# Layer 1's bounced rows on ScalarE's queue, a later adjacency conversion, turned waits and new turn lists in a four-layer kernel

### Which function is being tuned?

```python
# layer 0: keep the upper half of the channels by key, rescale
score = x.mean(rows); key = r ** (1 / score)
sel = key >= sort(key)[C - C // 2]
x = x * (sel & (r < 0.9)) * score.sum() / where(sel, score, 0).sum()
# layer 1: conditioned norm, 16-head attention, projection, norm again
gamma, beta = w @ Wg.T + bg, w @ Wb.T + bb          # one row per sample
h = gamma * ln(x) + beta
h1 = (softmax(q k.T) / 16 @ v) @ Wp.T + bp + x
x = gamma * ln(h1) + beta + h1
# layer 2: linear attention
xn = layer_norm(x); q = softmax(xn @ Wq + bq, channels of a head)
k = softmax(xn @ Wk + bk, rows); y = q @ (k.T @ v)
h = layer_norm(y) * (1 + scale(emb)) + shift(emb)
x = x + gate * (silu(h) @ out_W + out_b)
# layer 3: graph attention over the first 20 rows, two directions d
self_feat = concat(x, q) @ W_self.T + b_self
for d in range(2):
    A = adj if d == 0 else adj.T                    # int32, 11 labels
    cond, vb = A.sum(-1), A @ w_bias + b_bias
    output += gat_attention(self_feat, cond > 0, vb)
return x + relu(self_feat + output)
```

### What does the change do?

SyncE no longer waits for layer 1's rows; ScalarE gets a new stream "d" of two steps that writes them to DRAM and reads them back. On SyncE's queue the row vectors come before the wait for the written rows, and label, adjacency and the last weights come before the query row. The adjacency's conversion stands later in ScalarE's list. All four turn lists are new. In about twenty places two waits that stand together change places (two of them are shown). In layer 2 the key bias is computed by two instructions over both halves, one after the other, in place of one instruction for each half.

```diff
 ORDER = {
-    "act": "iipiiipaa1ai32311302c233133002213212100201i303i23203313212cc202c01313301123020203121131020103012013121220122313000300",
-    "pool": "ii1i320a01a2333a3222i1133120302012311i02301031201001332122002130",
-    "pe": "0h1230213ah12hh103hh1032haah1032a13123302132023303310322132121020121300332032032132112302012303013123010323213103121230120101012102020132210221013300300",
-    "dve": "a023102131a1230a12013a323021032131330222310003213221303132032023213211303230121231200101310321000120120021213030",
+    "act": "ipipiidiada1a31i2i331032233i3001223122101020313c0c32203313212c20201333c011123022003111231020010312301122202231313100000",
+    "pool": "ii1320ia0ia213a3332221132310032020311i12301021001233120213002130",
+    "pe": "h012321301hah123hhh1320haah1230a131023302312032303303122312210212103130032032032132113202013023103123103230213103121231020101012102020122302213011330000",
+    "dve": "a012321310a312a10231a3232000312331310212320003231223103132032032132121303230121230120011313021002011020022131030",
 }
...
             sp.dma_start(side_vec[1], a["side1"]).then_inc(s["ld_side1"], 16)
-            sp.wait_ge(s["p_turned"], 1)
-            sp.dma_start(kept[:, 0:2], side_rows[0:B, 0:2]).then_inc(s["p_kept"], 16)
             sp.dma_start(mask_bd[:], a["mask_bd"]).then_inc(s["ld_mask"], 16)
-            sp.wait_ge(s["p_kept"], 16)
-            spread(sp.dma_start, 0, 2, "p_rows")
             sp.dma_start(rowvec[:], a["rowvec"].rearrange("(o n) -> o n", o=1).to_broadcast([P, len(ROWVECS) * C + 1])
                          ).then_inc(s["ld_row"], 16)
+            sp.wait_ge(s["p_kept"], 16)
             sp.dma_start(w[:, slice(*WEIGHT_LOADS[1])], a["w"][:, slice(*WEIGHT_LOADS[1])]).then_inc(s["ld_w1"], 16)
...
+            sp.dma_start(label[:], a["label"]).then_inc(s["ld_label"], 16)
+            sp.dma_start(adj[:], a["adj"]).then_inc(s["ld_adj"], 16)
+            sp.dma_start(w[:, slice(*WEIGHT_LOADS[2])], a["w"][:, slice(*WEIGHT_LOADS[2])]).then_inc(s["ld_w2"], 16)
             sp.wait_ge(s["p_qrow"], 1)
             sp.dma_start(kept[:, 2:3], side_rows[0:B, 2:3]).then_inc(s["p_kept_q"], 16)
-            sp.dma_start(label[:], a["label"]).then_inc(s["ld_label"], 16)
-            sp.dma_start(adj[:], a["adj"]).then_inc(s["ld_adj"], 16)
             sp.wait_ge(s["p_kept_q"], 16)
             spread(sp.dma_start, 2, 3, "p_rows_q")
-            sp.dma_start(w[:, slice(*WEIGHT_LOADS[2])], a["w"][:, slice(*WEIGHT_LOADS[2])]).then_inc(s["ld_w2"], 16)
...
+            def rows_out():
+
+                yield
+                act.wait_ge(s["p_turned"], 1)
+                act.dma_start(kept[:, 0:2], side_rows[0:B, 0:2]).then_inc(s["p_kept"], 16)
+                yield
+                act.wait_ge(s["p_kept"], 16)
+                spread(act.dma_start, 0, 2, "p_rows")
...
                 yield
+                act.wait_ge(*done("l1_zt", n))
                 act.wait_ge(s["p_gains"], 1)
-                act.wait_ge(*done("l1_zt", n))
                 by_sample(ht[n], X, gain1, bias1, n, range(KC)).then_inc(s["l1_h", n], 1)
...
                 yield
+                pe.wait_ge(*done("l3_sft", n))
                 pe.wait_ge(*done("l3_tm", n))
-                pe.wait_ge(*done("l3_sft", n))
...
                 dve.wait_ge(*done("l2_kmax", n))
-                for k in range(KC):
-                    bias = V("L2bk", k)
-                    i = dve.scalar_tensor_tensor(kb[n][:, k], kmax[n][:, k], bias, bias.to_broadcast([P, TB]), ALU.subtract, ALU.add)
-                i.then_inc(s["l2_kb", n], 1)
+                bias = bc(V("L2bk"), 2, TB)
+                dve.tensor_tensor(kmax[n][:], kmax[n][:], bias, ALU.subtract).then_inc(s["l2_kmb", n], 1)
+                dve.wait_ge(*done("l2_kmb", n))
+                dve.tensor_tensor(kb[n][:], kmax[n][:], bias, ALU.add).then_inc(s["l2_kb", n], 1)
```

More of the change, by code:

```diff
@@ L58 @@
         l1_h1 n1b_st n1b_mv l1_a l1_x2 n2_st n2_mv
-        l2_kmax l2_kb l2_qv l2_qmax l2_ksum l2_krec l2_qsum l2_qrec l2_ctxs
+        l2_kmax l2_kmb l2_kb l2_qv l2_qmax l2_ksum l2_krec l2_qsum l2_qrec l2_ctxs
         l2_yr n2b_st n2b_mv l2_hv l2_s0 l2_s1 l2_og l2_x3
@@ L356, in tile @@
                 yield
+                pool.wait_ge(*done("l2_krec", n))
                 pool.wait_ge(s["ld_mask"], 16)
-                pool.wait_ge(*done("l2_krec", n))
                 pool.tensor_tensor(krec_bd[n], bc(bc(mask_bd[:], 1, KC), 1, TB),
@@ L364, in tile @@
                 yield
+                pool.wait_ge(*done("l3_nz", n))
                 pool.wait_ge(s["p_rows_q"], 32)
-                pool.wait_ge(*done("l3_nz", n))
                 pool.tensor_tensor(qb[n], qself_row[:, n], nz[n][:, 0:1].to_broadcast([P, C]), ALU.mult).then_inc(s["l3_qn", n], 1)
@@ L379, in tile @@
                 yield
+                pool.wait_ge(*done("l3_o", n))
                 pool.wait_ge(*done("l3_sfb", n))
-                pool.wait_ge(*done("l3_o", n))
                 pool.tensor_tensor(att[n][:, 0], att[n][:, 0], sfb[n][:], ALU.add).then_inc(s["l3_add", n], 1)
@@ L502, in tile @@
                 yield
+                act.wait_ge(*done("l2_yt", n))
                 act.wait_ge(s["p_gains"], 2)
-                act.wait_ge(*done("l2_yt", n))
                 by_sample(h2[n], X, gain2, bias2, n, range(1)).then_inc(s["l2_h", n], 1)
@@ L543, in tile @@
                     act.activation(p3t[n][:, d], bank.rearrange("p (j r) -> p j r", r=P), ACT.Copy).then_inc(s[f"l3_pts{d}", n], 1)
-            turns("act", {"p": keys(), "i": clear(), "a": side_work(), "c": cast(),
+            turns("act", {"p": keys(), "i": clear(), "a": side_work(), "d": rows_out(), "c": cast(),
                           "0": tile(0), "1": tile(1), "2": tile(2), "3": tile(3)})
@@ L626, in tile @@
                 yield
+                pe.wait_ge(*done("p_key", n))
                 pe.wait_ge(s["ld_ident"], 16)
-                pe.wait_ge(*done("p_key", n))
                 for b in range(TB):
@@ L634, in tile @@
                 yield
+                pe.wait_ge(*done("p_gt", n))
                 pe.wait_ge(s["ones_set"], 1)
-                pe.wait_ge(*done("p_gt", n))
                 for b in range(TB):
@@ L644, in tile @@
                 yield
+                pe.wait_ge(*done("p_stat", n))
                 pe.wait_ge(s["ld_const"], 16)
-                pe.wait_ge(*done("p_stat", n))
                 for k in range(KC):
@@ L665, in tile @@
                 yield
+                pe.wait_ge(*done("l1_h", n))
                 pe.wait_ge(s["ld_w0"], 16)
-                pe.wait_ge(*done("l1_h", n))
                 project_t(Y, "L1k", lambda k: ht[n][:, k], P).then_inc(s["l1_k", n], 1)
@@ L713, in tile @@
                 yield
+                pe.wait_ge(*done("l2_xn", n))
                 pe.wait_ge(s["ld_w1"], 16)
-                pe.wait_ge(*done("l2_xn", n))
                 project_t(X, "L2k", lambda k: xn[n][:, k], P).then_inc(s["l2_k", n], 1)
@@ L752, in tile @@
                 yield
+                pe.wait_ge(*done("l3_xts", n))
                 pe.wait_ge(s["ld_w2"], 16)
-                pe.wait_ge(*done("l3_xts", n))
                 project_row(X[:, 0:C], "L3s", x3t[n])
@@ L798, in tile @@
                     yield
+                    pe.wait_ge(*done(f"l3_p{d}", n))
                     if d == 1:
                         pe.wait_ge(*done("l3_vbd", n))
-                    pe.wait_ge(*done(f"l3_p{d}", n))
                     zz = z3[n][:, d].rearrange("p r h j -> p (r h j)")
@@ L895, in tile @@
                 yield
+                dve.wait_ge(*done("p_keyt", n))
                 dve.wait_ge(*done("p_key", n))
-                dve.wait_ge(*done("p_keyt", n))
                 dve.tensor_tensor(greater[n], bc(Y.rearrange("p (b c) -> p b c", b=TB), 1, KC), bc(lkey[:, :, bs], 3, C),
@@ L945, in tile @@
                 norm_stats(h1[n][:], "n1b")
+                dve.wait_ge(*done("n1b_mv", n))
                 dve.wait_ge(s["p_rows"], 32)
-                dve.wait_ge(*done("n1b_mv", n))
                 dve.scalar_tensor_tensor(z[n][:], h1[n][:], mv[n][:, 0:1], gain1_row[:, n], ALU.subtract, ALU.mult).then_inc(s["l1_a", n], 1)
@@ L960, in tile @@
                 dve.wait_ge(*done("l2_kmax", n))
-                for k in range(KC):
-                    bias = V("L2bk", k)
-                    i = dve.scalar_tensor_tensor(kb[n][:, k], kmax[n][:, k], bias, bias.to_broadcast([P, TB]), ALU.subtract, ALU.add)
-                i.then_inc(s["l2_kb", n], 1)
+                bias = bc(V("L2bk"), 2, TB)
+                dve.tensor_tensor(kmax[n][:], kmax[n][:], bias, ALU.subtract).then_inc(s["l2_kmb", n], 1)
+                dve.wait_ge(*done("l2_kmb", n))
+                dve.tensor_tensor(kb[n][:], kmax[n][:], bias, ALU.add).then_inc(s["l2_kb", n], 1)
                 yield
+                dve.wait_ge(*done("l2_v", n))
                 dve.wait_ge(s["ld_row"], 16)
-                dve.wait_ge(*done("l2_v", n))
```

(12 more changed lines are left out.)

### What did one profiled run look like?

One profiled execution on the slowest core, in us unless ns is written; L12 is line 12 of the kernel. 1 busy time (PEld: TensorE's weight loads), 2 busy tenths in 40 slices (PEclk: granted clock), 3 DMA queues, 4 the chain that ended last, 5 costly groups with the idle time before them and its releaser, 6 DMA issues.

```text
span 137.7 us, 3422 instructions; the slowest of 8 cores (135.1 to 137.7 us)
## 1 busy us (share of the span) xinstructions
PE 116.5 (85%) x1324; PEld 98.0 (71%) x1324; DVE 95.8 (70%) x270; ACT 74.9 (54%) x192; POOL 49.1 (36%) x87
## 2 busy tenths in 40 slices
PE   0789999989921999989898898999999999999800
PEld 0787697978810787868676666897989998988700
DVE  0249889984860548979999999979954774418980
ACT  2990005557505579596774876545155419697700
POOL 1100002432060000757685677243830358206240
PEclk9999999999996589999999999999999999999995
DMA  6899219999789700000000000000000000000004
GB/s 123 179 317 313 72 34 203 268 315 249 179 177 278 313 8 0 5 0 0 0 2 5 0 2 0 0 5 0 0 5 0 0 5 2 5 0 7 0 0 152
DMA packets 4674, 11.09 MB, mean 81 GB/s; under 512 B 692, under 2 KB 3132, under 8 KB 4164
## 3 DMA queue, kind: packets, MB, share of 16 engines
q1 hardware_dynamic: 4082, 10.50, 28.2%
q10 hardware_dynamic: 576, 0.38, 1.3%
HBM read 10.33 MB, written 0.55 MB: 79 GB/s over the span
## 4 chain that ended last, share of the span: by engine, by line
PE 44%; DMA 19%; DVE 19%; ACT 6%; issue 4%; SPq 3%; ACTq 1%; DVEq 0%
DMA adj<-in_adj 14%; PE bank L554 10%; PE bank L562 6%; DMA x<-in_x 4%; PE bank L568 3%; PE bank L691 3%; PE bank L794 3%; PE bank L632 3%; DVE stats L867 3%; PE bank L759 2%; PE bank L700 2%; PE bank L684 2%; ACT vbd L532 2%; PE bank L813 2%; DVE z L948 2%
## 5 line engine op out<-in xcount | busy, mean ns | idle before, releaser
L327 POOL TENSOR_TENSOR rstd<-mv,neg_half 128x1 f32<-128x1 f32 x16 | 9.1, 570 | 27.1 <-DVE mv L869 27.1
L554 PE MATMUL bank<-orow,w 128*128 128x40 f32 (+1 forms) x128 | 15.6, 278 | 0.0
L554 PEld LDWEIGHTS bank<-orow,w 128*128 128x128 f32 x128 | 15.0, 192 | 0.5 <-issue 0.2
L554 PE MATMUL bank<-ht,w 128*128 128x128 f32 x96 | 13.8, 291 | 1.2 <-ACT ht L482 0.8
L554 PEld LDWEIGHTS bank<-ht,w 128*128 128x128 f32 x96 | 12.3, 202 | 2.6 <-issue 2.5
L562 PE MATMUL bank<-w,ht 128*128 128x256 f32 x48 | 11.8, 381 | 0.0
L684 PE MATMUL bank<-kbd,q1t 64*64 64x256 f32 x64 | 5.0, 449 | 5.7 <-ACT vbd L460 5.7
L929 DVE TENSOR_REDUCE nmax<-bank 128x16 f32<-128x1024 f32 x4 | 4.8, 1222 | 7.1 <-PE bank L684 7.1
L562 PEld LDWEIGHTS bank<-w,ht 128*128 128x128 f32 x48 | 8.5, 190 | 0.8
L343 POOL TENSOR_TENSOR x<-h,sample_rows 128x256 f32<-128x256 f32 x4 | 3.1, 770 | 15.9 <-DVE h L943 15.9
L445 ACT ACTIVATE z<-x,nmean,rstd 128x256 f32<-128x256 f32 x8 | 4.8, 603 | 7.1 <-POOL nmean L332 7.1
(11 more groups left out here) (159 smaller groups left out, 313.4 us busy)
## 6 DMA issues: line engine op xcount, KB each, us to landing
w<-in_w SPq DMA_DIRECT2D x2, 1024.0 KB, 11.9
w<-in_w SPq DMA_DIRECT2D x1, 1792.0 KB, 10.7
sample_rows<-kept SPq DMA_DIRECT2D x2, 512.0 KB, 7.0
rowvec<-in_rowvec SPq DMA_DIRECT2D x1, 896.5 KB, 9.5
adj<-in_adj SPq DMA_DIRECT2D x1, 880.0 KB
first_w<-in_first_w SPq DMA_DIRECT2D x1, 768.0 KB, 11.8
first_w<-in_first_w SPq DMA_DIRECT2D x1, 512.0 KB, 6.7
cond_row<-in_cond SPq DMA_DIRECT2D x2, 256.0 KB, 14.1
```

The lines of the kernel that those rows point to most:

```text
L327: pool.tensor_tensor(rstd[n][:], mv[n][:, 1:2], neg_half[:], ALU.pow).then_inc(s[name + "_rs", n], 1)
L554: i = pe.matmul(dst[:, mh * n:(mh + 1) * n], W(name, k, mh * P, mh * P + P), rhs(k), start=(k == 0), stop=(k == KC - 1))
```

### What were the times without the change?

| | before |
|---|---|
| time, median of 3 runs | 140.24 us (139.92 to 140.99) |
| time of the profiled execution | 139.47 us |
| its span (slowest core; others from 135.1 us) | 137.7 us |
| TensorE busy | 116.5 us (85%), 1324 products |
| VectorE busy | 95.8 us (70%) |
| ScalarE busy | 74.9 us (54%) |
| GpSimd busy | 49.1 us (36%) |
| moved by DMA | 11.09 MB |
| chain that ended last, by engine | PE 44%, DMA 19%, DVE 19%, ACT 6%, issue 4% |

### Faster or slower?

Faster: a run takes 7.0% less time than it did.

The changed kernel took 130.5 us (median of 4 runs, 130.01 to 130.96), beside 140.12 us for the kernel before on the same chip: the ratio is 0.9302, with a 95% interval of 0.925 to 0.9355. Medians and ranges here are of all runs, ratios of the undisturbed ones alone. The profiled execution took 130.53 us, and the span of its slowest core was 128.7 us.

A forecast was written before the change was run, and what follows sets the result against it. The prediction held the kernel bound between 37 and 43 us by the adjacency's transfer, for which ScalarE waits. Gains of 5.5 and 1.5 us against 1.3 us of charges gave 140.2 - 7 + 1.3 = 134.5 us, range 132.0 to 137.8 us.

The forecast's parts named there:

- ScalarE's wait for the adjacency: Between 37 and 43 us, ahead of ScalarE's first adjacency conversion: the 5.5 us wait should go altogether.
- The clock's share: In the 7 us after the wait, 5.66 us of TensorE products ran at about half clock; 1.5 us taken back.
- the charge of 1.3 us: Costs set against the 7 us gain: 0.7 us for ScalarE's DMA issues, 0.6 us for turned waits and key bias.
- 0.7 us for ScalarE's new DMA issues: Three issues at 0.40 us each, 1.2 us, where ScalarE itself idles but TensorE has no idle time; charged 0.7 us.
- 0.6 us for turned waits and the new key bias: Turned waits and layer 2's rewritten bias, one wait more, with VectorE nearly full between 60 and 85 us; charged 0.6 us.
- a risk of up to 4 us: From 60 us on, the engines' new turns fit badly with one another; could cost 4 us.
- some microseconds sooner: Adjacency's landing: sooner because SyncE sends row vectors in idle time before 17.45 us; said no longer to matter.
- The time of the worst case: Badly fitting turns from 60 us and ScalarE waiting for the bounce, each could cost 4 us; kernel ends at 141.5 us.

### Why the direction was right and the size was not

**The main cause.** The kernel before had its first conversion of the adjacency behind nine tile turns of ScalarE. The data landed some 5.5 us after ScalarE had come to it; ScalarE stood still, TensorE stood idle for 5.73 us behind it and then ran at half clock for about 5 us. Moving the four conversions later in ScalarE's list, and nothing else, took the kernel from 140.25 to 132.34 us (ratio 0.9441, 0.9379 to 0.9502). Putting them back, in the changed kernel with everything else new, gave 138.14 us. That is about four fifths of the 9.6 us. The rest comes from the other moves in the turn lists: the kernel before with all four new lists, and with its old queues, waits and key bias, took 130.48 us.

**The cause was named rightly.** The forecast put the gain into ScalarE's wait for the adjacency (5.5 us) and its follow-up on TensorE's clock (1.5 us), 7 us in all. The conversions alone brought 7.9 us, or by the ratio 7.8 us with an interval of 7.0 to 8.7 us. In this kernel an engine can't step over a turn that waits. On the Trainium skill's page "Trainium Architecture — The Big Picture", section "Inside one NeuronCore", each engine has its own instruction stream and meets the others only through semaphores. The trace agrees: TensorE's 5.73 us of idle time end with ScalarE's copy to `vbd` (L460), 1.45 us after the adjacency landed at 42.89 us.

**The clock's share was set somewhat too low.** The forecast took back 1.5 us for the products that ran at half clock after the stall. With TensorE kept busy by 36 filler products during the wait, the next 32 products took 3.24 us in place of 5.65 us on a core where the clock held, 2.4 us less, and the kernel gained 2.0 us (ratio 0.9855, 0.9796 to 0.9914, from the five shortest of ten runs). That is 1.2 to 2.9 us, so the kernel's time alone does not exclude 1.5 us. The closer reading was at hand: 5.66 us of products in a stretch of mean clock 0.55 would have taken little more than half of that at the full clock. The Trainium skill's page "TensorE: Matmul & The Clock Gate", section "What's actually happening", says that the default state is throttled and that activity releases the throttle. By that, filler in the wait should hold the clock, and the run with the filler agrees on seven cores of its profiled execution, with waits of 3.6 to 6.6 us; on the eighth, where the wait was 6.8 us and TensorE idled another 2.53 us after the filler, the clock was low again.

**The spread of the cores adds nothing to this.** The adjacency landed at a different time on each core, so ScalarE's wait was between 4.0 and 5.7 us, and the cores' spans lay between 135.1 and 137.7 us. The metric is the slowest core, and the forecast took the wait of that core, so the spread is already in its 5.5 us. With the conversions moved the spans lay between 129.0 and 130.3 us, half as wide. On the slowest core TensorE's 5.73 us of idle time and the 2.4 us that its next 32 products lost at half clock make 8.1 us, which is near the 7.9 us measured; the forecast's 1.5 us for the clock is the term that was short.

**The step that failed is the charge of 1.3 us.** The forecast charged 0.7 us for ScalarE's new DMA issues and 0.6 us for turned waits and the new key bias, and took the rest of the new turn lists as worth nothing except as a risk of up to 4 us. In fact the new lists with the old queues, waits and bias took 130.48 us, and the whole change on the same chip 130.55 us. So the charged parts together cost nothing that shows (0.2 us by the ratios, give or take 0.7 us), and the lists gain a further 1.4 to 1.9 us beyond the conversions (by the ratios 0.9441 and 0.9341, or by the medians 132.34 and 130.48 us, on two chips; the intervals of the two ratios together leave it between about 0.4 and 2.4 us). The charge not paid and the gain put at nothing make 2.7 to 3.2 of the 4.0 us that the forecast missed; the rest is about the 0.9 us by which the stall had been set too low.

**Two side steps.** The forecast expected the adjacency to land some microseconds sooner. With the new queues and the early conversions it landed between 39.6 and 44.0 us over the cores, against 40.2 to 42.9 us before, so it did not; nothing in the sum hung on it. The time of the worst case, 141.5 us, is not the sum of its parts either: two costs of 4 us on top of 134.5 us make 142.5 us. Neither cost showed.

**Why the issues cost so little.** They were even longer than forecast, 0.54 us for the write and 1.57 us for the two reads on the slowest core, in place of 1.2 us in all. But ScalarE had 8.87 us of idle time until the rows were made, and of the reads only the last part was in the way. In the kernel before, on every core, the first `ht` of layer 1 started 1.82 us after ScalarE's small copy of the gains. With the reads issued between the two it started 2.03 us after it on the slowest core (1.79 to 2.44 us over the eight cores). That delay of 0.2 us, up to 0.6 us on one core, does not show in the time of the whole kernel. The forecast named the idle time and still charged 0.7 us.

**What the lists do.** One thing that the traces show is that they bring ScalarE's side work out of the way of a critical turn. With the conversions alone moved, a clearing (0.60 us) and a conversion (0.52 us) stand on the chain in front of the copy that feeds layer 2's first product; in the new list the clearings come far earlier, the conversion just behind, and the copy starts 1.6 us sooner (51.70 in place of 53.30 us, on one core). That this is what the lists gain is argued from the traces; no run moved the clearings alone.

**What stays open.** The turned waits and the bias may be worth up to 1 us, offset by the queues: with the old waits and bias put back the kernel took 131.59 us, but on another chip and with an interval (ratio 0.9302 to 0.9452) that reaches the changed kernel's own 0.9302 and 0.9357. Which of the four lists brings the further 1.4 to 1.9 us was not tried either.

### What carries over to other kernels?

In a list of turns that is fixed, put a step that waits for a late transfer behind the turns that do not need it, at a place that the engine reaches after the data have landed on the slowest core, and still ahead of its consumer. Count a stall of TensorE at its length plus what its next products lose at half clock, read from like products at full clock, and take both from the slowest core. Look whether small side work (clearings, conversions) stands right in front of a step that feeds the critical engine. Do not charge an issue or a wait at its full length where the engine was idle before it.

### What did the runs show of the hardware?

With the row vectors sent in SyncE's idle time and the adjacency ahead of the query row, the adjacency did not land sooner where that could be seen: between 39.6 and 44.0 us over the eight cores, against 40.2 to 42.9 us before. On the slowest core it was issued at 23.41 us and landed at 44.03 us, against 23.74 and 42.89 us before. In the changed queues the last weights (1792 KB) were issued right behind it, where before they were issued 39.10 us into the run; whether they slowed it was not tried.

The same transfer landed up to 2.7 us apart on the eight cores of one execution of the kernel before (40.19 to 42.89 us).

TensorE's clock, granted at 1.00 through 4.10 us of filler products, stayed there after 0.79, 1.36 and 2.26 us of idle time behind the filler. After 2.53 us behind it on another core, and after 5.73 us without filler, the next energies ran at half speed (1.98 and 1.99 us in place of 1.09 us).

Three DMA issues on ScalarE's queue took 0.54 us and 1.57 us (the two reads together) on the slowest core. In the eight cores of that execution the two reads took 1.30 to 1.99 us.
